# Two weight clips on GpSimd placed ahead of a layer norm, other widths of the final tiles, and other places of the weight splits

### What is the reference?

```python
x = x + tanh(g_xattn[0]) * attention_0(layernorm(x), ctx, ...)   # 32 heads of 128, 8 key/value groups
x = x + tanh(g_ffn[0])   * ffn_0(layernorm(x), weight)
x = x + tanh(g_xattn[1]) * attention_1(layernorm(x), ctx, ...)   # 16 heads of 96, 4 key/value groups
x = x + tanh(g_ffn[1])   * ffn_1(layernorm(x), A, B, Wr, br)     # 8 routed experts of rank 16

def ffn_0(x, weight):                       # weight: 1024 x 1024, the "wf" slabs
    x_scale = 448 / max(max(abs(x)), 1e-12)
    w_scale = 448 / max(max(abs(weight)), 1e-12)
    x_sim = clip(x * x_scale, -448, 448)
    w_sim = clip(weight * w_scale, -448, 448)
    return x_sim @ w_sim * (1 / (x_scale * w_scale))
```

### Which lines change?

GpSimd's clips of wf 5 and wf 6 (WP 5, WP 6) stand ahead of the FFN's LN in the list of steps instead of behind XN, and GpSimd no longer waits for XN's results before WP 5. The final tiles are 512, 384 and 128 columns wide. The splits have new places, and VectorE's clip of wf 7 comes at step 401.

```diff
-UP_COLS = (slice(0, 384), slice(384, 768), slice(768, HID))
+UP_COLS = (slice(0, 512), slice(512, 896), slice(896, HID))
...
     final_output(L0, range(2, G))
+    put("WP", 5)
+    put("WP", 6)
     put("LN", 1)
     put("XN", 1)
-    for k in range(5, KS - 1):
-        put("WP", k)
     for j in range(PAIRS):
         if j == PAIRS - 1:
             turn_x(1)
...
 HIGHS_AT = (
-    3, 3, 5, 7, 17, 18, 22, ...
+    3, 3, 5, 6, 17, 17, 20, ...
 )
 LOWS_AT = (
-    3, 3, 6, 7, 10, 20, 22, ...
+    2, 3, 5, 9, 10, 10, 17, ...
 )
 CLIPS_AT = (
-    412,
+    401,
 )
...
                     if at[e] == 1:
                         pool.wait_ge(most_chain, 6)
-                    if e[1] == 5:
-                        pool.wait_ge(x_spread, 2)
                     wait_loaded(pool, slab)
```

### Where does the old version spend its time?

One profiled execution on the slowest core, in us unless ns is written; L12 is line 12 of the kernel. 1 busy time (PEld: TensorE's weight loads), 2 busy tenths in 40 slices (PEclk: granted clock), 3 DMA queues, 4 the chain that ended last, 5 costly groups with the idle time before them and its releaser, 6 DMA issues.

```text
span 379.4 us, 5155 instructions; the slowest of 8 cores (376.9 to 379.4 us)
## 1 busy us (share of the span) xinstructions
PE 367.3 (97%) x1861; PEld 302.6 (80%) x1861; DVE 298.3 (79%) x450; ACT 249.9 (66%) x425; POOL 67.8 (18%) x50
## 2 busy tenths in 40 slices
PE   7899999999999999999999999999988999999995
PEld 6687777887778787878787878988967997887774
DVE  1658647649877798989898989796799979889785
ACT  2626523254684889798898795962573888898941
POOL 1003114000301010101181435831711000000000
PEclk9899999999999999999999999999999999999999
DMA  7992723367951995989997667875910995956001
GB/s 176 282 340 80 250 82 105 111 229 182 308 172 18 335 292 175 279 221 315 268 318 190 228 159 244 218 202 171 287 40 0 232 294 182 220 184 212 0 1 50
DMA packets 23082, 72.57 MB, mean 191 GB/s; under 512 B 2640, under 2 KB 4000, under 8 KB 23056
## 3 DMA queue, kind: packets, MB, share of 16 engines
q1 hardware_dynamic: 23056, 72.24, 63.8%
HBM read 71.77 MB, written 0.46 MB: 190 GB/s over the span
## 4 chain that ended last, share of the span: by engine, by line
PE 76%; DVE 10%; ACT 8%; DMA 2%; issue 1%; POOL 1%; SPq 0%; DVEq 0%; ACTq 0%
PE bank L675 16%; PE bank L676 16%; PE bank L677 16%; PE bank L855 5%; PE bank L686 4%; PE bank L682 4%; PE bank L683 4%; PE bank L875 3%; PE bank L872 2%; DVE w_lo L1121 2%; PE bank L873 2%; ACT probs L1068 2%; DMA c_raw<-ctxT 2%; ACT probs L1072 2%; DVE wf_lo_values L1139 1%
## 5 line engine op out<-in xcount | busy, mean ns | idle before, releaser
L1121 DVE TENSOR_TENSOR w_lo<-w_raw,w_hi 128x1024 fp32r<-128x1024 f32 (+3 forms) x128 | 140.0, 1128 | 22.0 <-ACT w_hi L1018 17.6
L1018 ACT ACTIVATE w_hi<-w_raw 128x1024 fp32r<-128x1024 f32 (+3 forms) x127 | 121.3, 989 | 27.6 <-DMA w_raw<-wq 9.7
L675 PE MATMUL bank<-w_hi,xT 128*112 128x512 f32 (+1 forms) x148 | 55.7, 376 | 0.0
L677 PE MATMUL bank<-w_hi,xT 128*112 128x512 f32 (+1 forms) x148 | 55.6, 376 | 0.0
L676 PE MATMUL bank<-w_lo,xT 128*112 128x512 f32 (+1 forms) x144 | 54.0, 375 | 0.0
L675 PE MATMUL bank<-w_hi,cT 128*125 128x512 f32 (+1 forms) x120 | 47.4, 395 | 2.7 <-DVE w_lo L1121 2.7
L676 PE MATMUL bank<-w_lo,cT 128*125 128x512 f32 (+1 forms) x120 | 46.7, 389 | 0.0
L677 PE MATMUL bank<-w_hi,cT 128*125 128x512 f32 (+1 forms) x120 | 46.5, 388 | 0.0
L1068 ACT ACTIVATE probs<-bank,nmax 112x487 f32<-112x487 f32 x48 | 31.4, 667 | 5.3 <-DVE nmax L1272 5.0
L665 POOL TENSOR_SCALAR probs<-probs,rinv 112x487 f32<-112x487 f32 x12 | 8.3, 689 | 129.5 <-DVE rinv L1277 129.5
L677 PEld LDWEIGHTS bank<-w_hi,xT 128*112 128x112 f32 x148 | 25.8, 174 | 5.8
(11 more groups left out here) (173 smaller groups left out, 690.2 us busy)
## 6 DMA issues: line engine op xcount, KB each, us to landing
w_raw<-wo SPq DMA_DIRECT2D x44, 512.0 KB, 6.9
w_raw<-wq SPq DMA_DIRECT2D x32, 512.0 KB, 7.0
w_raw<-wq SPq DMA_DIRECT2D x16, 384.0 KB, 6.9
w_raw<-wv SPq DMA_DIRECT2D x8, 512.0 KB, 5.9
w_raw<-wf SPq DMA_DIRECT2D x8, 512.0 KB, 5.9
w_raw<-wk SPq DMA_DIRECT2D x7, 512.0 KB, 11.6
w_raw<-wv SPq DMA_DIRECT2D x8, 384.0 KB, 4.7
wf_raw_values<-wf SPq DMA_DIRECT2D x5, 512.0 KB, 6.4
```

Source lines behind the costliest of these rows:

```text
L675: pe.matmul(out, stat[0], mov[0], start=start, stop=False)
L677: return pe.matmul(out, stat[1], mov[0], start=False, stop=stop)
L1018: act.activation(high_of(slab)[:, begun:], raw_of(slab)[:, begun:], ACT.Copy).then_inc(w_high, 1)
L1121: return dve.tensor_tensor(out, raw, f32(high), ALU.subtract)
```

### How fast was the old version?

| | before |
|---|---|
| time, median of 3 (lowest to highest) | 380.4 us (379.9 to 380.65) |
| profiled execution: its own time, span of the slowest core | 381.31 us, 379.4 us |
| spans of the eight cores | 376.9 to 379.4 us |
| TensorE busy | 367.3 us, 97% |
| VectorE, ScalarE, GpSimd busy | 298.3 us, 249.9 us, 67.8 us |
| TensorE waits for VectorE `w_lo`, `wf_lo_values`, `xn` | 3.2 us (longest 2.7), 1.3 us, 0.7 us |
| final additions (VectorE, three tiles of 384, 384, 256 columns) | start 375.25 us, 1.53 us together |
| issues of the three stores | start 375.89 us, 1.33 us together |

### Did it help?

The kernel needs nearly the same time, 0.28% more.

The changed kernel takes 381.69 us (median of 22) against 380.25 us for the kernel before (median of 22). The ratio of the means is 1.0028, 95% interval 1.0016 to 1.0039, which is about 1.07 us slower; the medians lie further apart (1.44 us) than the means. Executions in which some or all cores of one half of the chip ran at a mean clock of 0.925 or less (423.3 us in one of the 22) are left out of all ratios, mean spans and counts. The profiled execution goes the other way: 380.38 us, slowest span 378.5 us, against 381.31 us and 379.4 us. One profile of each kernel is therefore no measure of the difference; it shows stages, and the many executions show the time.

What follows compares the result with a forecast made beforehand. TensorE, in order and busy for 97% of the span, was taken as the bound. At the FFN 2.6 - 1.3 + 0.2 = +1.5 us, less 0.1 us for new places, gave +1.4 us: 381.8 us, range 380.4 to 383.2 us.

Steps and rivals of the forecast that it cites:

- The root waits for two clips that wait for a slab: GpSimd before the FFN: clips run from about 260.2 to 268.6, so the layer norm's root ends at about 269.6.
- TensorE stops for about 2.6 us: At the FFN's transposes: VectorE's last xn piece moves about 3.8 us, slack is 0.8 us, so TensorE stops about 2.6 us.
- The 1.28 us wait before the fourth FFN slab goes: In the FFN matmuls: earlier clips free ScalarE, VectorE has wf 3 ready sooner, removing TensorE's 1.28 us wait.
- The 0.2 us kept for the last slabs: At the last FFN slabs: VectorE idles nearly 4 us in XN, then has much work, so 0.2 us of waiting stays.
- The final tiles cost nothing: At the kernel's end: first addition starts a little later, last store is smaller, together taken as nothing.
- The new places give 0.1 us: TensorE's other waits, outside the FFN, are few; the splits' new places take 0.1 us off.
- The way to a faster kernel: Strongest opposite case, clips to early w_lo waits: about 379.3 us; faster by over 0.2% had chance 0.12.

### Why the prediction came true, and which of its terms missed

The forecast was 381.8 us, slower by 1.4 us, because GpSimd would compute the layer norm's root only after two clips and TensorE would stop at the FFN's transposes. Measured are 381.69 us and 1.07 us. The direction was right, and the stop that was to cause it is there; several terms were not right, their errors partly cancelled, and a cause that stood in no term adds to the time. That the number came so close is in part luck.

The main cause of the measured outcome is that place of the clips. Moved alone, in a kernel otherwise as before, they made it slower by 0.30% (0.17 to 0.43%), as much as the whole change (0.28%). With the root put back ahead of the clips in the changed kernel, the difference from the kernel before was 0.08% (-0.10 to 0.27%), and the varying stop was gone from all eight cores.

A second cause is the new places of the first splits, with which more cores fall to TensorE's lower clock at the start. Put alone into the kernel before, they cost 0.13% (0.01 to 0.24%); the changed kernel without them was 0.14% (-0.07 to 0.34%) slower than the kernel before, and the whole change, on the same chip, 0.26% (0.10 to 0.41%). The 0.14% are what the place of the clips and the final tiles cost, less what the rest of the change gains. So by the middle values the two causes weigh about the same in the finished kernel; the intervals are too wide to show the split.

- **The root waits for two clips that wait for a slab.** Right. The clips on core 5 began at 259.17 (forecast 260.2), but took 7.81 us instead of 8.37, and the root 0.57 us instead of 1.01, so it ended at 267.5 and not at 269.6. Of these 2.1 us, 1.5 us are only that this core was earlier in this execution (the root's input was ready at 262.40, in the profile before at 263.89); the chain itself was 0.6 us shorter than forecast.
- **TensorE stops for about 2.6 us.** This is the step that failed, in size and in kind. In the changed kernel's profile TensorE waits there 0 to 1.85 us by core. From the last products of the attention to the first FFN matmul the cores take 0 to 2.3 us more than before, 1.06 us in the mean (0.66 us ahead of the transposes and 0.40 us because their second half waits too). It isn't one number: it depends on when the slab lands on that core. Where the clips began 5.2 us before the root's input was ready, TensorE did not wait; where they began 3.2 us before it, TensorE waited 1.7 us. The time is that of the slowest of eight cores. Beside executions on the same chip the mean core was 0.15 us faster than before while the slowest was 0.93 us slower. The forecast reached nearly the right sum by charging every core a stop that is near the worst core's.
- **The 1.28 us wait before the fourth FFN slab goes.** Right: the FFN matmuls went from 12.59 to 11.08 us, 1.51 us less. This needs the new places as well: with the old places and early clips, 0.6 to 1.1 us of that wait stayed, and with the new places and late clips it grew to 1.8 us. The 0.2 us kept for the last slabs were not needed: these matmuls took 11.08 or 11.09 us on every core.
- **The final tiles cost nothing.** Missed by 0.32 us. With the new tiles alone the last stretch took 5.32 to 5.48 us against 5.05: the first store can be issued only 0.29 us later, and the three issues stand back to back behind it.
- **The new places give 0.1 us.** Missed, for the first twelve places of each list have the other sign. Put alone into the kernel before, they cost 0.13%, and the share of cores with a low mean clock rose from 14 of 208 to 13 of 88, while the other cores kept their time. In the changed kernel with the root ahead of the clips 37 of 88 cores were low, against 33 of 176 before on that chip, and the four low cores of its profile all fell between 12 and 16 us. From the end of the FFN to the final tiles the changed kernel was 0.53 us faster in the mean of the cores, but not all of that is the later places: with the old ones there, the same stretch took 88.29 us in the profile before and 88.01 us in another, against 87.76 us.
- **What was not in the sum at all: the clock.** Besides the falls at the start there are falls after the stop. In the changed kernel with the old first places, two cores stopped for 2.39 and 2.49 us at the transposes, and the granted clock then fell: on the first of them it was 0.61 in the mean from 272 to 276 us, with matmuls of 384 columns 0.32 us apart at first and 0.18 us apart from 275.1 us on, so the lower of two levels, 1.2 GHz, and then the full 2.4 GHz. That cost them another 1.5 us each: those two cores were the slowest at 380.0 and 379.6 us. The Trainium skill, TensorE: Matmul & The Clock Gate, Part 1, names these two levels and says that the engine is at the lower one by default and after idling; the trace agrees on these two cores, while on a core of the kernel with the clips moved alone a stop of 2.39 us was followed by no fall. In the changed kernel's executions the slowest core was a low one in 10 of 12, and an estimate by drawing cores at random out of these puts the slowest at 378.3 us instead of 379.2 us if low cores were as rare as before. Read so, the stop used up what the change gained elsewhere, and the low cores, some by the stop and some from the start, made the kernel slower.

The way to a faster kernel (clips of 3.7 us each, a stop of little more than 1 us, the wait of 1.28 us gone, TensorE's early waits shorter by about one) came true in its first three parts for the mean core: the pair of clips took 7.38 or 7.39 us on six cores, the mean delay was 1.06 us, the wait was gone. The early waits stayed: those of 0.3 us and more between 3 and 20 us add up to 1.9 us by core in both profiles. The mean core did become faster; the time is that of the slowest, and it did not.

What stays open: how much of the slowest core's 0.93 us comes from falls at the transposes and how much from falls at the start, and why the new first places make the latter commoner. In the changed kernel's own two profiles five of sixteen cores were at a low clock between 11 and 16 us and none at the FFN; the executions without a profile page show only a mean clock for the whole span, in which the two look alike. The changed kernel with the old first places should have parted them, but its interval (0.9993 to 1.0034) holds both answers.

### What carries over to other kernels?

Work that waits for a transfer, placed in an in-order engine ahead of a short step of the critical chain, makes that chain wait for the transfer; its length then differs from core to core, and with eight independent cores the slowest draw is the time. So size such a move by its worst core, not its mean, and compare spans of all cores over many executions: here the mean core became faster while the kernel became slower. Count the cores that fell to the lower clock as well: a move that leaves all other cores as they were can still cost time by that count alone. Places tuned to an early transfer have to be judged together with it, for putting back only one of the two was worse (0.55% slower than the kernel before) than either whole.

### What did the runs show of the hardware?

- Operations of VectorE and GpSimd that ran side by side were slower, but not all of them. In the changed kernel with the root ahead of the clips, beside GpSimd's clip, VectorE's scaling of one half of xn took 1.56 us instead of 0.49 us and its clamp 1.22 us instead of 0.43 us, whereas on the first half, likewise beside the clip, both took their usual time. GpSimd's pair of clips took 8.37 us in the kernel before and 7.38 to 7.81 us in the changed one. The Trainium skill, GPSIMD Engine Reference, section 8, says that GpSimd shares its SBUF interfaces with VectorE and that VectorE instructions in a 2-port mode or with two SBUF inputs contend; the longer operations agree with it, but why the first half was spared no run here shows.
- A stop of 2.4 to 2.5 us was followed by a fall of TensorE's clock on two cores and, of the same length (2.39 us), by none on core 6 of the kernel with the clips moved alone (granted clock 1.00 from 268 to 290 us). In the changed kernel with the clips put back behind XN, a wait of 1.8 us in the FFN was followed by a fall on one of eight cores (0.58 from 280 to 284 us, 1.5 us more in these matmuls). The length of a stop does not decide alone.
- The time from issue to landing of the wf slabs, lowest to highest, was 4.7 to 7.6 us on one core and 6.3 to 8.7 us on another in the same execution (the changed kernel with the old first places), with the same instructions on both.
